# New fixed offsets for the list scheduler of a two-layer kernel, and a new price for its SyncE sends

## What was changed

The values in `EARLIER` for turns 0, 1, 2 and 7 are replaced (those for -1 and 8 stay), and two steps of the play on SyncE get other prices: the placing of a half's rows in the score stack goes from 0.7 us on the engine and 4.5 us behind it to 3.3 and 2.6, the sending of the maxima from 0.3 and 2.4 to 0.55 and 2.3. No instruction is added, removed or changed in shape. What changes is the order of each engine's instructions within a turn, and the PSUM slot of some groups.

```diff
 EARLIER = {
     -1: {'begin0': -51, 'ln0': -2, 'tok0': -49, 'w': -4, 'x0': -151},
-    0: {'P0': 267, 'V0': 170, 'begin0': -114, 'close0': -110, 'dT': 105, 'down': -91, 'exp': -144, 'fci': -97, 'front0': 183, 'gT': 81,
...
+    0: {'P0': 92, 'V0': 43, 'begin0': -153, 'close0': -67, 'dT': 74, 'down': 95, 'exp': -30, 'fci': -87, 'front0': 75, 'gT': -56,
...
-    2: {'P0': 80, 'P1': -87, 'V0': 87, 'V1': -93, 'begin0': -68, 'begin1': 87, 'close0': -81, 'close1': -124, 'down': -98, 'exp': 2,
-        'fc': -90, 'front0': -98, 'front1': -80, 'gate': -100, 'keys': -21, 'kv': 79, 'kw': 28, 'lin': 98, 'ln0': -163, 'ln2': -122,
-        'ln3': -126, 'ln4': -26, 'mask0': -91, 'mask1': 52, 'max0': -14, 'max1': -93, 'nw': 20, 'out0': -72, 'out1': -109, 'parts0': 100,
-        'parts1': 76, 'state': -70, 'store': 4, 'tok0': -110, 'tok1': -88, 'u': -14, 'wT': 112, 'ws': 74, 'x0': 16},
...
+    2: {'P0': 89, 'P1': -79, 'V0': -102, 'V1': -128, 'begin0': -76, 'begin1': 116, 'close0': -33, 'close1': 15, 'down': 59, 'exp': 30,
+        'fc': 9, 'front0': -12, 'front1': -74, 'gate': -100, 'keys': -80, 'kv': -98, 'kw': -80, 'lin': 52, 'ln0': -57, 'ln2': -125,
+        'ln3': 11, 'ln4': -41, 'mask0': -137, 'mask1': -37, 'max0': 15, 'max1': -10, 'nw': -78, 'out0': 37, 'out1': -105, 'parts0': 27,
+        'parts1': 112, 'state': -7, 'store': 121, 'tok0': -50, 'tok1': -82, 'u': 14, 'wT': 19, 'ws': 50, 'x0': 135},
...
@@ -219,7 +218,7 @@
                 last = ("P", 0, 7 + 8 * hh) if L == 1 or 3 not in self.stages else ("P", 1, 15 + 16 * hh)
-                self.add("SP", b, ("place", L, hh, x), 0.7, [("DVE", ("rb", L, hh, x)), ("PE", last)], late=4.5)
+                self.add("SP", b, ("place", L, hh, x), 3.3, [("DVE", ("rb", L, hh, x)), ("PE", last)], late=2.6)
@@ -268,7 +267,7 @@
-            self.add("SP", parts, ("rows", L, q), 0.3, [("ACT", ("mxc", L, q))], late=2.4)
+            self.add("SP", parts, ("rows", L, q), 0.55, [("ACT", ("mxc", L, q))], late=2.3)
```

## The computation

```python
# layer 0 attention: 16 heads of width 16, segments of 64 tokens
scores = einsum('bnhd,bmhd->bhnm', q, k) / sqrt(16)         # causal
out_t = softmax(scores within own and previous segment) @ v
pcs = (softmax(scores) * exp(index_decays)).sum(rows of a segment)
w = decayed running sum of pcs over segments, normalised
out_lin = q @ einsum('brhs,bshd,bshe->brhde', w, k, v)
y = (tw * out_t + (1 - tw) * out_lin) @ Wc.T
# layer 0 mlp: inputs and weights rounded to blocks of FP4 (704 inner columns)
h = silu(fp4_linear(x, w_gate)) * fp4_linear(x, w_up); fp4_linear(h, w_down)
# layer 1 attention: q, k, v with LoRA, ALiBi, causal softmax
p = softmax(q k / sqrt(16) + alibi + mask); o = p @ v; o @ Wp.T
# layer 1 mlp: int8 weights dequantised by scales (1024 inner columns)
z = silu(hf @ w1 + fc1_bias) @ w2 + fc2_bias
```

## Baseline

| | |
|---|---|
| median of 3 runs | 1856.09 us (1854.44 to 1858.57) |
| profiled execution | 1856.18 us, span 1854.3 us |
| mean granted TensorE clock | 0.959 |
| PE busy | 1679.2 us (91%) |
| DVE busy | 1491.3 us (80%) |
| ACT busy | 849.2 us (46%) |
| POOL busy | 362.0 us (20%) |

### Its profile

How to read it: one execution, slowest core, us unless ns; L and a number is a source line. 1 busy time by engine, 2 the same in 40 slices (tenths; PEclk the granted TensorE clock), 3 DMA queues, 4 the chain that set the end, 5 groups by cost and what they waited for, 6 DMA issues and landing times. The chain is left out here.

```text
span 1854.3 us, 33801 instructions
## 1 busy us (share of the span) xinstructions
PE 1679.2 (91%) x12272; PEld 990.7 (53%) x12272; DVE 1491.3 (80%) x3952; ACT 849.2 (46%) x2043; POOL 362.0 (20%) x646
## 2 busy tenths in 40 slices
PE   3788787998999999998999999998999989997987
PEld 1354446564575556654575545654565545755634
DVE  6899787978888788978888788878889887786743
ACT  2643382537525364436625275344634366243341
POOL 2152013211122022110222021220221101320020
PEclk9798898999999999998999989998999999998998
DMA  9403305140232322150332302341321402200500
GB/s 198 63 18 65 45 14 71 25 46 24 37 48 38 44 43 32 29 63 13 47 48 36 40 20 36 48 55 27 47 36 30 53 13 36 48 2 1 82 2 12
DMA packets 75683, 75.66 MB, mean 41 GB/s; under 512 B 7999, under 2 KB 73967, under 8 KB 75503
## 3 DMA queue, kind: packets, MB, share of 16 engines
q1 hardware_dynamic: 62846, 60.92, 24.3%
q10 hardware_dynamic: 12672, 12.58, 2.2%
HBM read 17.77 MB, written 4.19 MB: 12 GB/s over the span
## 5 line engine op out<-in xcount | busy, mean ns | idle before, releaser
L861 PE MATMUL ps<-ST 111*128 111x256 bf16 (+7 forms) x1024 | 263.5, 317 | 57.4 <-ACT E L1246 36.1
L1246 ACT ACTIVATE E<-ps,NM 128x256 f32<-128x256 f32 (+3 forms) x512 | 258.3, 514 | 85.0 <-DVE NM L1559 56.9
L1552 DVE TENSOR_REDUCE BM<-ps 128x8 f32<-128x512 f32 (+2 forms) x384 | 228.0, 594 | 27.7 <-PE ps L862 25.4
L1603 DVE TENSOR_REDUCE TM<-ps 128x1 f32<-128x384 f32 (+3 forms) x384 | 210.3, 593 | 43.8 <-PE ps L862 43.1
L1278 ACT ACTIVATE E<-ps 128x1024 f32<-128x1024 f32 (+3 forms) x256 | 170.1, 702 | 141.9 <-PE ps L966 83.3
L1822 POOL TENSOR_SCALAR_AFFINE_SELECT E<-E 128x512 f32<-128x512 f32 x128 | 84.6, 661 | 759.4 <-ACT E L1264 759.4
L1832 POOL TENSOR_SCALAR_AFFINE_SELECT E<-E 128x256 f32<-128x256 f32 x256 | 125.5, 495 | 519.3 <-ACT E L1278 517.6
L862 PE MATMUL ps<-M,idb 128*128 128x128 bf16 x1024 | 208.7, 230 | 0.0
L861 PEld LDWEIGHTS ps<-ST 96*128 96x128 bf16 (+1 forms) x1024 | 104.0, 102 | 185.3 <-ACT E L1246 68.4
L1102 PE MATMUL ps<-WgT,hTB 128*128 128x352 f32 x512 | 163.7, 467 | 0.6 <-ACT hTB L1174 0.5
L1644 DVE RECIPROCAL rd<-ps 128x512 f32<-128x512 f32 x32 | 107.3, 3352 | 35.8 <-PE ps L981 19.3
(11 more groups left out here) (181 smaller groups left out, 3049.3 us busy)
## 6 DMA issues: line engine op xcount, KB each, us to landing
ST<-PT SPq DMA_DIRECT2D x384, 128.0 KB, 6.0
xn_keys<-in_x ACTq DMA_DIRECT2D x8, 512.0 KB, 3.9
xA<-in_x ACTq DMA_DIRECT2D x8, 512.0 KB, 3.8
out<-xC ACTq DMA_DIRECT2D x8, 512.0 KB, 2.9
w<-in_fc_q SPq DMA_DIRECT2D x2, 1024.0 KB
Wqkv<-in_wqkvT SPq DMA_DIRECT2D x2, 768.0 KB, 5.5
ST<-MXT SPq DMA_DIRECT2D x64, 12.0 KB
xB<-in_fc_s SPq DMA_DIRECT2D x2, 512.0 KB, 4.3
```

The costliest lines, as they stand in the source:

```text
L861: pe.matmul(d, ST[0:K, 0, p, c * P:(c + 1) * P], ST[0:K, 1, p, 0:w], start=True, stop=False)
L1246: ins = act.activation(E[:, i % 4, jj, 0:w], slot(now, key)[:, n * T // 2:n * T // 2 + w], ACT.Exp, bias=NM[:, i % 4, jj:jj + 1], accum_ou ...
L1552: return bm, counted(dve.tensor_reduce(bm, d.rearrange("p a (g n) -> p a g n", n=SEG), X, ALU.max))
L1603: dve.tensor_reduce(TM[:, c, positions], d, X, ALU.max, negate=True).then_inc(frees(now, key), 1)
```

## Measured

New time over old: 1.0234, so slower.

The changed kernel takes 1899.6 us (1897.05 to 1904.21) against 1856.9 us (1854.44 to 1858.57): a ratio of 1.0234, 95% interval 1.0208 to 1.0259. It is slower by 43 us.

A forecast was written before the change was run, and what follows sets the result against it. The prediction took TensorE to bound the full turns; 7.5 us won in five full turns and 2.5 us in turns 0, 1 and 7 gave 1856 - 10 = 1846 us, range 1824 to 1870 us.

The forecast's parts named there:

- TensorE bounds the full turns, with about 8 us idle a turn, and the change acts through its idle time: Full turns: TensorE busy 203.0 of 211 us, VectorE 176.7; only order and PSUM slots change, so idle time or clock can.
- The full turns gain 1.5 us each, 7.5 us in all: Full turns' new order: 1.5 us less in each of five, out of 8 idle and 6 of clock, giving 7.5 us.
- Turns 0, 1 and 7 gain 2.5 us together: Turns 0, 1 and 7, with replaced entries: 2.5 us less together, added to the full turns' 7.5 us.
- The price itself brings little: Score matmuls waited for a placement's landing only once, 10.5 us, against 36.1 us for slots; the orders bring the gain.
- The new price of 5.9 us lies nearer to the 6.0 us of a landing: Placement's last send in the play: the new 3.3 + 2.6 = 5.9 us fits the 6.0 us landing better than 5.2.
- The strongest way to the other side: slots held longer by exponentials, 1871 us: Full turns: exponentials and maxima hold PSUM slots longer, 3 us more in each of five; slower by over 0.2%, chance 0.30.
- The clock, up to 6 us a turn: Full turns: TensorE's mean granted clock of 0.97 leaves at most about 0.03 x 203 = 6 us to win.

## Afterwards

### Why the prediction was wrong

The prediction said 1846 us, faster, within 1824 to 1870 us. The kernel takes 1899.6 us, 43 us more than before.

**The main cause.** The five full turns went from 214.6 to 221.0 us each, 32 us together, and all of it is idle time of TensorE (49.1 to 81.7 us) with the same work and the same clock. The new full-turn order, from the new table and the new prices, put into the kernel before by itself cost 32 us (1.0155, 1.0129 to 1.0181). The other 11 us lie, on balance, in the remaining turns. That order sets TensorE at work that is not ready on the chip: behind placement sends, a send of maxima, VectorE's parts of the maxima, and the first exponential of a turn. With one send of maxima moved ahead of a placement, and nothing else, the kernel took 1887.6 us, 12 less than the changed kernel. With the waits at five such places filled or removed it took 1877.2 us, 22 less. In the full turns that is 17.8 of the 32.6 us of added idle time; the rest lies in smaller waits that were not taken apart, and a few us of the 22 are the granted clock.

**Why the order went wrong.** The play, the list scheduler's simulation that makes the orders from the durations in its table of steps, forecast 211.9 us for the new full turn against 213.3 for the old; the chip gave 221.0 against 214.6. The play is off by 1.3 us for one order and by 9.1 us for the other. Its new price of a placement, six sends that SyncE issues in a row, is 3.3 + 2.6 = 5.9 us. On the chip, six sends take 3.86 us to issue, and from the first issue to the last landing a placement of layer 0 takes 10.0 us (median of 32 placements; 10.2 in the kernel before). Two in a row, with which the second half of layer 1 is placed, took 14.6 us from the first issue to the score matmul, and the play has 9.2. The old order has TensorE work for 21.5 us between the matmul that allows this placement and the one that needs it, so a wrong price cost nothing. The new one has too little: that distance is 15.5 us in the changed kernel, and it stayed 15.5 to 16.0 us when GpSimd's work beside it was cut. A send of maxima, 2.85 us in the play, lands 2.1 to 2.2 us after its issue when nothing stands ahead of it, so that price is not too low; it is 4.6 to 5.2 us behind the six sends of a placement, as the new order has one. If the play's times are worked out again for the same fixed orders with each send as measured in its place, the play has 213.3 us for the old full turn, about 216 for the new one, and 15.5 us for the distance above: some 4 us of the missing 9.1 come back, and the ranking turns round. This is an estimate from the play, not a run: no kernel was ordered with such prices. Of the other 5 us, 1.0 arises at the turn's first exponential, behind ACT's copy of xA to xB, which the play does not have, and about 1.5 at the first transpose of layer 1's maxima, whose parts are 0.11 us a step in the play and 0.17 to 1.20 on the chip; the rest was not taken apart.

Now the steps of the prediction, one by one.

- *TensorE bounds the full turns, with about 8 us idle a turn, and the change acts through its idle time.* Right: it was 9.8 us a turn, and the loss in the full turns is idle time. But the 8 us were used as a bound on what can be won, and nothing bounds what can be lost: TensorE, busy for 204.8 of 214.6 us, had little room to make up for a late input.
- *The full turns gain 1.5 us each, 7.5 us in all.* This is the step that failed, in sign and size: they lost 6.4 us each. No row supported a gain; it was put at a share of the idle time that was left.
- *Turns 0, 1 and 7 gain 2.5 us together.* Also wrong: turn 1 gained 4.0 us, but turns -1 and 0 lost 2.2 and turn 7 lost 4.3. Turns 8 and 9 stood in the sum at nothing and lost 6.7. Turn 8's entry is unchanged, so its new order comes from the new price. With the old table and the new prices turns 8 and 9 take 164.6 us against 156.2 before, and with the new table and the old prices 157.3.
- *The price itself brings little.* This step failed too. The two prices with the old table cost 36 us (1.0183, 1.0157 to 1.0209). A price enters the level of every step ahead of a send, so the orders of ten turns change. The play itself has 218.2 us for the full turn then, instead of 213.3; the chip took 219.1. With the new table and the old prices it is 111 us (1.0604). Table and prices can't be judged apart. The reading that matmuls had waited for a landing only once was right for the old order. The new one waits for sends in each full turn.
- *The new price of 5.9 us lies nearer to the 6.0 us of a landing.* This misread the row. The 6.0 us are those of one send from its issue; a placement is six sends in a queue, and its last landing comes about 10 us after the first issue. Both prices, 5.2 and 5.9 us, were far too low.
- *The strongest way to the other side: slots held longer by exponentials, 1871 us.* The direction was right, the mechanism a side matter. The wait behind ACT's exponentials grew by only 4.7 us over the five turns, from 21.2 to 25.9, and part of that is the turn's start. The waits that carry the loss are for sends and for VectorE.
- *The clock, up to 6 us a turn.* It played no part in the full turns: 0.98 in both traces.

**GpSimd and VectorE.** In the changed kernel the subtraction of 16 columns that makes a remainder of the maxima took up to 1.44 us, 570 ns on average against 202 before. The holds were there before too, on the cast ahead of it (558 ns on average, 379 in the changed kernel), but TensorE had other work then. With GpSimd's key multiplications cut to an eighth the subtraction took 205 ns, but the kernel took 1905.0 us all the same. In the stretch before the score matmul the placement's sends ended last, and over the full turns 6.9 us less idle time met 9.1 us more busy time at a granted clock of 0.96 instead of 0.98. The Trainium skill, page "SBUF — State Buffer", section "SBUF: two separate sides", says that VectorE and GpSimd share a pair of ports by an exclusive lock, held for a whole instruction; the traces agree, as all 36 lengthened casts and subtractions of these parts end within 0.1 us of the end of a GpSimd instruction.

The Trainium skill, page "DMA: Bandwidth & Descriptors", section "Anatomy of one DMA — SWDGE (gpsimd) path", gives about 2.0 us of fixed cost for one DMA, most of it the wait for the write's receipt, for DMAs issued by GpSimd. The sends here are issued by SyncE. A 12 KB send of maxima with nothing ahead of it landed 2.1 to 2.2 us after its issue, near that figure. With six others ahead of it the same send took 4.6 to 5.2 us, and the matmul in the trace began 4.9 us after its issue. The measured number is the one to plan with.

### What to carry to other kernels

A model that orders a kernel is tested on each order that it proposes, step by step against the trace, since its error depends on the order: 1.3 and 0.9 us a turn for the old table with the old and the new prices, 9.1 for the new table with the new prices and 12.5 with the old. A gain of 1.4 us a turn that such a model forecasts, smaller than that error, is no evidence. Price a send from its first issue to its last landing with what stands ahead of it in the queue, not from the landing time of one DMA. When several engines are late near one place, look at the distance between two fixed events around it before a wait is removed: where it doesn't shrink, another wait ends last. And compare busy time as well as idle time: what a run takes off the one can come back in the other by the granted clock.

### What the runs showed of the hardware

- VectorE's small instructions between SBUF tiles wait for GpSimd. Of the cast and the subtraction that make the first remainder of the maxima, 17 and 19 of 32 were lengthened by over 60 ns in the changed kernel, and all 36 ended within 0.1 us of the end of a GpSimd instruction; in the kernel before it was 12 and 2, all 14 likewise. A cast of 16 columns took up to 2.2 us in the kernel before instead of 0.17.
- SyncE needs 0.61 us to issue each placement send and 0.75 us for a send of maxima. A send of maxima that became ready within a placement waited for the rest of it, over 3 us.
- What stands ahead of a send in the queue is part of its time. A send of maxima landed 2.1 to 2.2 us after its issue with nothing ahead of it and 4.6 to 5.2 us after it behind six sends of a placement; behind a whole double placement it was 5.4 to 7.0 us in the full turns of the kernel before, where nothing waited for it. Six sends of a placement took 10.0 us from the first issue to the last landing, twelve 14.3 to 15.1 us.
